# Splitting 192 features as 128 and 64 rows, with the 64 in both halves of TensorE's array, in a 32-image tower

### What does this kernel compute?

```python
h = tokens(x)                                    # (32, 731, 192)
n = layernorm(h)                                 # block 1: state-space block
xn = n * rsqrt(mean(n * n) + eps) * w_norm
x_in, z = split(xn @ w_in)                       # 192 -> 2 x 384
u = silu(causal_conv4(x_in) + conv_b)
h = h + n + (scan(u, ...) * silu(z)) @ w_out
xt = layernorm(h)                                # block 2: one of 8 experts
hid = gelu(einsum('td,edr->ter', xt, w1) + b1)   # 192 -> 8 x 64
h = h + (hid * onehot) @ w2 * route_prob_max     # router: 192 -> 64 -> 8
q, k, v = layernorm(h) @ w_qkv                   # block 3: 12 heads of 16, 192 -> 3 x 192
attn = softmax((q k^T / 4) * (1 - temperature * eye))
h = h + (attn v) @ w_proj + b_proj
h = h + tree_ffn(layernorm(h))                   # block 4: 21 nodes
```

### What does the change do?

The 192 features become a block of 128 rows and a block of 64 rows. Every tile that holds the 64-row block (`w_in`, `w_1`, `w_qkv`, `w_norm`, and the transposed `xTE` and `xTY`) holds it twice, in partitions 0 to 63 and 64 to 127. A feature-major job does the 128-row block for both column halves, then the 64-row block: the first column half from the lower rows and the second from the upper rows, into different banks. The value projection does the same over pairs of token tiles that lie in different banks. The transposes of the second block are made twice, as matmuls with the identity into columns 0 to 63 and 64 to 127 of the array. The router takes rows 0 to 127 and 0 to 63, without a second copy. The transposes of the tree block (`x4T`), the output projection and the rest keep 96 rows. Each changed job has one more semaphore increment, by itself, behind its wait.

```diff
-        w_in = sb("w_in", [KD, 2, 2 * DI])
+        w_in = sb("w_in", [128, 2, 2 * DI])
...
-        xTY = sb("xTY", [KD, 2, TW])
-        xTE = sb("xTE", [KD, 2, TW])
+        xTY = sb("xTY", [128, 2, TW])
+        xTE = sb("xTE", [128, 2, TW])
...
+                def load_split(dst, src):
+                    load(dst[:, 0], src[0:128])
+                    load(dst[0:64, 1], src[128:D])
+                    load(dst[64:128, 1], src[128:D])
...
-                    a.activation(xTE[:, m, :], pv.flat(job)[0:KD, 0:TW], ACT.Copy).then_inc(pv.free(job), 1)
+                    a.activation(xTE[:, m, :], pv.flat(job)[:, 0:TW], ACT.Copy).then_inc(pv.free(job), 1)
...
+            def split_features(pv, job, n, w, cols, x, c_terms=()):
+
+                t.wait_ge(pv.free(job), pv.vacant(job))
+                t.sem_inc(waits_apart, 1)
+                for lhsT, rhs in [(w[:, 0, cols], x[:, 0, :])] + list(c_terms):
+                    for c in range(2):
+                        t.matmul(pv.slot(job)[0:n, c, 0:CW], lhsT=lhsT, rhs=rhs[:, c * CW:(c + 1) * CW],
+                                 start=rhs.shape[0] == 128, stop=False)
+                for c in range(2):
+                    rows = slice(64 * c, 64 * c + 64)
+                    ins = t.matmul(pv.slot(job)[0:n, c, 0:CW], lhsT=w[rows, 1, cols], rhs=x[rows, 1, c * CW:(c + 1) * CW],
+                                   start=False, stop=True)
+                ins.then_inc(pv.full(job), 1)
+
+            def split_tokens(pv, job, j0, nj, x, w, cols):
+
+                t.wait_ge(pv.free(job), pv.vacant(job))
+                t.sem_inc(waits_apart, 1)
+                for first in range(2):
+                    pair = range(first, nj, 2)
+                    for k in range(2):
+                        for j in pair:
+                            rows = slice(64 * (j // 2), 64 * (j // 2) + 64) if k else slice(0, 128)
+                            ins = t.matmul(pv.slot(job)[:, j // 2, D * (j % 2):D * (j % 2) + D],
+                                           lhsT=x[rows, k, 128 * (j0 + j):128 * (j0 + j) + 128], rhs=w[rows, k, cols],
+                                           start=k == 0, stop=k == 1)
+                ins.then_inc(pv.full(job), 1)
...
             def transposes(pv, name, src, ready, first):
...
                     t.wait_ge(pv.free(job), pv.vacant(job))
+                    t.sem_inc(waits_apart, 1)
                     for j in range(NT):
+                        o = pv.flat(job)[:, 128 * j:128 * j + 128]
                         if m == 0:
                             t.wait_ge(ready, first + j + 1)
                             t.sem_inc(waits_apart, 1)
-                        ins = t.transpose(pv.flat(job)[0:KD, 128 * j:128 * j + 128], src[:, j, KD * m:KD * m + KD], ident[:, :])
+                            ins = t.transpose(o, src[:, j, 0:128], ident[:, :])
+                        for r0 in (0, 64) if m else ():
+                            ins = t.matmul(o[r0:r0 + 64], lhsT=src[:, j, 128:D], rhs=ident[:, :], start=True, stop=True,
+                                           tile_position=(0, r0))
                     ins.then_inc(pv.full(job), 1)
...
-                    feature_major(pv, f"xz{m}", 128, [(w_in[:, k, 128 * m:128 * m + 128], xTE[:, k, :]) for k in range(2)])
+                    split_features(pv, f"xz{m}", 128, w_in, slice(128 * m, 128 * m + 128), xTE)
...
-                    token_major(pv, f"v{q}", j0, nj, [(xTY[:, k, :], w_qkv[:, k, 2 * D:3 * D]) for k in range(2)])
+                    split_tokens(pv, f"v{q}", j0, nj, xTY, w_qkv, slice(2 * D, 3 * D))
...
-                        ins = t.matmul(pv.slot("route")[:, 0, E * j:E * j + E], lhsT=xTY[:, m, 128 * j:128 * j + 128],
-                                       rhs=w_route[:, m, :], start=m == 0, stop=m == 1)
+                        rows = slice(0, 128 >> m)
+                        ins = t.matmul(pv.slot("route")[:, 0, E * j:E * j + E], lhsT=xTY[rows, m, 128 * j:128 * j + 128],
+                                       rhs=w_route[rows, m, :], start=m == 0, stop=m == 1)
...
-                    feature_major(pv, f"hid{m}", 128, [(w_1[:, k, 128 * m:128 * m + 128], xTY[:, k, :]) for k in range(2)],
-                                  [(shut_e[:, m, :], hotT[:, :])])
+                    split_features(pv, f"hid{m}", 128, w_1, slice(128 * m, 128 * m + 128), xTY, [(shut_e[:, m, :], hotT[:, :])])
...
-                        feature_major(pv, f"{'qk'[w]}{m}", KD, [(w_qkv[:, k, col:col + KD], xTY[:, k, :]) for k in range(2)])
+                        split_features(pv, f"{'qk'[w]}{m}", KD, w_qkv, slice(col, col + KD), xTY)
```

More of the change, by code:

```diff
@@ L359, in tower @@
         w_out = sb("w_out", [128, ND, D])
-        w_route = sb("w_route", [KD, 2, E])
+        w_route = sb("w_route", [128, 2, E])
         b_route = sb("b_route", [128, E])
-        w_1 = sb("w_1", [KD, 2, E * R])
+        w_1 = sb("w_1", [128, 2, E * R])
         b_1 = sb("b_1", [128, 4])
@@ L366, in tower @@
         shut_e = sb("shut_e", [2 * E, 4, 128], BF16)
-        w_qkv = sb("w_qkv", [KD, 2, 3 * D])
+        w_qkv = sb("w_qkv", [128, 2, 3 * D])
         self_w = sb("self_w", [KD, 2, H])
@@ L464, in tower @@
         b_tok = x15[0:FP, 0:D]
-        w_norm = ers[0:KD, 0, 0:2]
+        w_norm = ers[:, 0, 0:2]
         scr_qk = nc.dram_tensor("scr_qk", (2, 3, D, T2), BF16).ap()
@@ L497, in _ @@
                 load(misc[0:KD, 536:548], ap["L1_attn_temperature"].rearrange("h a b -> (h a b)").partition_broadcast(KD))
-                load(w_in[:, :, :], ap["L0_attn_w_in"].rearrange("(m p) n -> p m n", p=KD))
-                load(w_norm, ap["L0_attn_w_norm"].rearrange("(m p) -> p m", p=KD), slow=True)
+                load_split(w_in, ap["L0_attn_w_in"])
+                load_split(w_norm, ap["L0_attn_w_norm"])
                 load(conv_w[:, :, :], ap["L0_attn_conv_w"].rearrange("(m p) k -> p m k", p=128))
@@ L510, in _ @@
                 load(w_out[:, :, :], ap["L0_attn_w_out"].rearrange("(m p) n -> p m n", p=128))
-                for k in range(2):
-                    load(w_1[:, k, :].rearrange("p (e r) -> p e r", e=E),
-                         ap["L0_ffn_w1"].rearrange("e (k p) r -> p k e r", p=KD)[:, k])
+                load_split(w_1[:, :, :].rearrange("p k (e r) -> p k e r", e=E), ap["L0_ffn_w1"].rearrange("e h r -> h e r"))
                 load(b_1[:, :], ap["L0_ffn_b1"].rearrange("e r -> (e r)").rearrange("(m p) -> p m", p=128), slow=True)
                 load(w_2[:, :, :], ap["L0_ffn_w2"].rearrange("e r n -> (e r) n").rearrange("(m p) n -> p m n", p=128))
-                load(w_qkv[:, :, :], ap["L1_attn_w_qkv"].rearrange("(m p) n -> p m n", p=KD))
+                load_split(w_qkv, ap["L1_attn_w_qkv"])
                 load(w_pr[0:KD, :, :], ap["L1_attn_w_proj"].rearrange("(m p) n -> p m n", p=KD))
@@ L613, in _ @@
                 v.wait_ge(s_setup_t, 2)
-                v.tensor_copy(w_route[:, :, :].rearrange("p m n -> p (m n)"), PS[0:KD, 5, 0:2 * E])
+                v.tensor_copy(w_route[:, 0, :], PS[:, 5, 0:E])
+                v.tensor_copy(w_route[0:64, 1, :], PS[0:64, 5, E:2 * E])
                 v.tensor_tensor(b_route[:, :], misc[:, 528:536], PS[:, 6, 0:E], ALU.add)
@@ L648, in _ @@
                 for m in range(2):
-                    t.matmul(PS[0:KD, 5, m * E:(m + 1) * E], lhsT=s15[0:R, m * KD:(m + 1) * KD],
+                    t.matmul(PS[0:128 >> m, 5, m * E:(m + 1) * E], lhsT=s15[0:R, 128 * m:128 * m + (128 >> m)],
                              rhs=misc[0:R, 128:136], start=True, stop=True)
@@ L1147, in y2_scalar @@
                     a.wait_ge(pv.full(job), pv.filled(job))
-                    a.activation(xTY[:, m, :], pv.flat(job)[0:KD, 0:TW], ACT.Copy).then_inc(pv.free(job), 1)
+                    a.activation(xTY[:, m, :], pv.flat(job)[:, 0:TW], ACT.Copy).then_inc(pv.free(job), 1)
                 yield "rexp"
@@ L1732, in _, with feature_major @@
         def _(t):
-            def feature_major(pv, job, n, terms, c_terms=()):
+            def feature_major(pv, job, n, terms):
                 t.wait_ge(pv.free(job), pv.vacant(job))
                 for c in range(2):
-                    both = list(terms) + list(c_terms)
-                    for k, (lhsT, rhs) in enumerate(both):
+                    for k, (lhsT, rhs) in enumerate(terms):
                         ins = t.matmul(pv.slot(job)[0:n, c, 0:CW], lhsT=lhsT, rhs=rhs[:, c * CW:(c + 1) * CW],
-                                       start=k == 0, stop=k == len(both) - 1)
+                                       start=k == 0, stop=k == len(terms) - 1)
+                ins.then_inc(pv.full(job), 1)
[22 more added lines that the diff above has]
+                                           start=k == 0, stop=k == 1)
                 ins.then_inc(pv.full(job), 1)
@@ L1761, in transposes, with transposes_x4 @@
                             t.sem_inc(waits_apart, 1)
```

(17 more changed lines are left out.)

### What did one profiled run look like?

The page is one execution under the profiler, slowest core; times in us unless marked ns, Lnnn a source line. Parts: engine busy times, 40 slices in busy tenths (PEclk is TensorE's granted clock), DMA queues, the critical chain, the costliest instruction groups (busy, mean ns, idle before and its releaser), DMA issues.

```text
span 8444.3 us, 128971 instructions
## 1 busy us (share of the span) xinstructions
PE 7410.8 (88%) x44631; PEld 4512.5 (53%) x44631; DVE 5668.8 (67%) x10828; ACT 3950.7 (47%) x5076; POOL 1129.1 (13%) x951
## 2 busy tenths in 40 slices
PE   6995788899888888888998888888889989888887
PEld 6994455555555555455555555555445555555554
DVE  1004577767777777777777777777777777777777
ACT  0001255555454555555555444555555554544554
POOL 2222111101111111111110111111111010111111
PEclk9886699989998898889989998898899998998998
DMA  3331111111111111111111111111111111111111
GB/s 85 90 91 30 30 37 28 36 34 37 31 30 37 29 32 37 37 37 28 34 37 37 28 33 37 27 34 37 37 31 34 34 37 35 30 33 37 27 34 36
DMA packets 259665, 316.89 MB, mean 38 GB/s; under 512 B 32657, under 2 KB 246906, under 8 KB 258852
## 3 DMA queue, kind: packets, MB, share of 16 engines
q1 hardware_dynamic: 258852, 306.76, 15.2%
HBM read 193.24 MB, written 131.91 MB: 39 GB/s over the span
## 4 chain that ended last, share of the span: by engine, by line
PE 55%; DVE 19%; issue 8%; ACT 8%; POOL 1%; DVEq 0%; DMA 0%; ACTq 0%; SPq 0%; PEld 0%; POOLq 0%; PEldq 0%
PE PS L1739 17%; PE PS L1982 12%; PE PS L1748 8%; PE PS L1927 7%; ACT big L1236 4%; DVE smax L1667 3%; DVE decays L1327 3%; PE PS L1762 2%; PE PS L1836 2%; PE PS L1985 2%; DVE decays L1326 1%; DVE gated L1335 1%; DVE gated L1334 1%; PE PS L1866 1%; PE PS L1906 1%
## 5 line engine op out<-in xcount | busy, mean ns | idle before, releaser
L1667 DVE TENSOR_REDUCE smax<-PS 128x1 f32<-128x732 f32 (+1 forms) x2338 | 2110.4, 913 | 1082.9 <-PE PS L1985 876.4
L1236 ACT ACTIVATE big<-PS 128x732 f32<-128x732 f32 (+1 forms) x2304 | 1784.9, 778 | 2248.4 <-PE PS L1985 1464.3
L1982 PE MATMUL PS<-big 96*128 96x366 bf16 (+3 forms) x9284 | 2324.0, 349 | 533.0 <-DVE smax L1667 318.5
L1982 PEld LDWEIGHTS PS<-big 96*128 96x128 bf16 (+3 forms) x9284 | 869.3, 110 | 1818.3 <-DVE smax L1667 529.9
L1985 PE MATMUL PS<-negbig,identb 128*128 128x128 bf16 (+4 forms) x5416 | 1201.3, 223 | 0.0
L1927 PE MATMUL PS<-big,V 128*17 128x366 f32 (+1 forms) x9248 | 1056.5, 536 | 97.2 <-issue 72.2
L1985 PEld LDWEIGHTS PS<-negbig,identb 128*128 128x128 bf16 (+1 forms) x5416 | 590.8, 109 | 199.6 <-issue 64.6
L972 POOL TENSOR_SCALAR V<-Vn 128x384 f32<-128x384 f32 x98 | 95.2, 972 | 3904.6 <-ACT Vn L1139 3494.7
L1739 PE MATMUL PS<-xTE,w_in 96*128 96x366 f32 x1632 | 558.0, 489 | 24.2 <-DVE x L1361 11.2
L1739 PEld LDWEIGHTS PS<-xTE,w_in 96*128 96x128 f32 x1632 | 314.5, 198 | 229.0 <-issue 22.0
L1739 PE MATMUL PS<-xTY,w 96*128 96x366 f32 x1056 | 404.9, 507 | 8.5 <-ACT hotT L1154 8.5
(11 more groups left out here) (264 smaller groups left out, 10854.3 us busy)
## 6 DMA issues: line engine op xcount, KB each, us to landing
big<-scr_qk SPq DMA_DIRECT2D x1188, 91.5 KB, 3.3
scr_qk<-decays SPq DMA_DIRECT2D x132, 411.8 KB, 3.4
big<-in_x SPq DMA_DIRECT2D x34, 588.0 KB
scr_h<-hY SPq DMA_DIRECT2D x33, 576.0 KB, 2.8
hX<-scr_h SPq DMA_DIRECT2D x32, 576.0 KB, 3.7
scr_emb<-scr_tok SPq DMA_DIRECT2D x32, 546.8 KB
inner<-scr_emb SPq DMA_DIRECT2D x34, 480.0 KB
out<-hX SPq DMA_DIRECT2D x33, 480.0 KB
```

The costliest lines, as they stand in the source:

```text
L1236: a.activation(halves(PT[0:w, GH * (n % 2) + hh, :]), pv.wide(job, w), ACT.Exp).then_inc(pv.free(job), 1)
L1667: v.tensor_reduce(smax[0:w, hd, j:j + 1], pv.wide(job, w), AX.XY, ALU.max).then_inc(pv.free(job), 1)
L1982: ins = t.matmul(pv.slot(job)[0:w, c, 0:CW], lhsT=left[0:n_rows, 128 * j:128 * j + w], rhs=right[0:n_rows, c0:c0 + CW], start=True, stop=l ...
```

### How fast was the old version?

| | before |
|---|---|
| time, median of 3 runs | 8431.28 us (8427.99 to 8443.08) |
| the profiled execution's own time | 8446.32 us |
| its span | 8444.3 us |
| TensorE matmuls busy | 7410.8 us (88%) |
| VectorE busy | 5668.8 us (67%) |
| ScalarE busy | 3950.7 us (47%) |
| TensorE's mean granted clock | 0.89 of full speed |
| TensorE busy from 4000 to 6000 us | 1794.67 of 2000.00 us |

### What was expected?

TensorE was taken to bound the kernel (55% of the chain): 326 and 38 us removed, 90 us added by transposes, net 274 us, of which 70%, 190 us, reaches the end, giving 8240 us, range 8150 to 8360 us.

### What happened to the run time?

New time over old: 1.007, so slower.

The changed kernel takes 8488.67 us (median of 5 runs, 8472.03 to 8517.63) against 8431.28 us before: ratio 1.007, 95% interval 1.0044 to 1.0097. It is slower by 57 us, where 190 us less was forecast; the measured time lies above the whole of the forecast range (8150 to 8360 us).

What follows compares the result with a forecast made beforehand.

Steps and rivals of the forecast that it cites:

- The direction: Whole kernel: faster at 0.85, within 0.2% at 0.04, slower at 0.11; loop order and transfers stay.
- The overlap of the row halves: Feature-major jobs: row tiles writing different banks overlap, eight passes cost as six, removing 326 us of 1305.0 us.
- The row on which the forecast leaned: Attention product: eight passes of 366 columns in four column tiles take 0.81 us, taken as showing that separate tiles overlap.
- The value projection: Value projection: the row split removes a quarter of its 153.2 us, 38 us.
- The transposes: Three of five transposes per body make their second block twice, 24 passes for 6 transposes: 90 us added.
- The share that reaches the end: End time: 70% of 274 us gets through, 190 us, as score products wait longer for VectorE's maxima.
- the TensorE sum: TensorE work: 364 us removed, 90 us added by transposes, net 274 us less.
- The strongest rival in the prediction: Row halves do not overlap, nothing is removed, transposes add 90 to 150 us: about 8530 us; slower had 0.11.
- Its milder form: Row halves overlap by half, giving a time near 8340 us; no separate chance given.
- 364 us: TensorE work removed in all: 326 us from feature-major jobs and 38 us from the value projection.

### Why was the prediction wrong?

**The direction: a branch got slow, and it was not in the sum.** The forecast added up TensorE's work and said that the order of the loop and the transfers stay; the price of a jump in TensorE's program stood in the sum at nothing. The main cause of the slower result is that price. The changed jobs make TensorE's program longer, from 5754 to 6058 instructions as compiled, and that moved the branch that jumps over the tail steps from 236 to 28 instructions behind a multiple of 256. There it is reached before the block of code with its target has been fetched: its median time rose from 0.353 to 3.608 us, and it was slow in 31 of the 32 turns of the loop. Idle time in front of the group behind it, the output projection of the state-space block, rose from 47.2 to 151.3 us, and that group also ran slower (277.3 us busy against 256.5 us in the changed kernel without the stall), at a mean granted clock of 0.75 behind the slow branches against 0.83 there. With 48 idle semaphore increments ahead of its loop, which put the branch at the same 28, the kernel before took 8518.15 us in place of 8431.98 us. With 80 of them, which put it at 108, the changed kernel took 8393.79 us in place of 8488.67 us. So some 95 us of the result are the position of code and nothing that the change computes; without it the change gains about 0.5%. The Trainium skill, Runtime: NRT & Kernel Launch, section Instruction fetch mechanics, says that code comes in 16 KiB blocks of 256 instructions, and that a taken branch whose target is not in the current window of two pages waits for a fetch. The traces agree: 16 KB packets, and a branch of 0.45 us where the packet starts 2.8 us ahead of it and of 2.7 to 3.9 us where it starts behind it. The target, 259 instructions on, lies in the very next block in all of these kernels, so what counted here is whether that block had been asked for in time.

**The overlap of the row halves: right mechanism, two thirds of the size.** The prediction took each feature-major job (the products of the transposed features with `w_in`, `w_1`, and `w_qkv` for q and k) from eight passes down to six, a quarter of 1305.0 us, 326 us. With each instant counted once these jobs fell from 1299.4 to 1089.7 us, by 210 us (216 us with the expert masks' passes, which stand in the same jobs). The halves do run together: the two first passes of a pair start 7 ns apart, at 4111.448 and 4111.455 us in the trace of the changed kernel, and with both column halves on the lower rows it took 8600.16 us in place of 8393.79 us, 206 us more. But a job loses about 0.1 us three times. In a steady row of 128-row passes one starts every 0.307 us. In the job at 4110 us, from the last of them to the first 64-row pass it is 0.398 us, from the first pair to the second 0.412 us, and from there to the next job 0.400 us. Two of the three are changes of tiling, the middle one is not. The weights of the first pair are not loaded behind a running pass, as they are elsewhere: the first 64-row load starts at 4111.447 us, together with its matmul. The Trainium skill, TensorEngine Tiling (Array Packing), section Key Properties, says that changing the tiling mode, not just the tile, drains TensorE. The first and the last of these gaps agree with it, and so does the router below, with 0.09 us for each change. The row on which the forecast leaned, the attention product in four column tiles, already showed that such an overlap is not full: its eight passes take 0.74 us from the first to the next instruction (4068.92 to 4069.66 us), where two passes of 0.307 us would be 0.61 us.

**The value projection: wrong sign.** Minus 38 us was forecast, plus 24 us came (153.2 to 177.1 us). Its first job, four token tiles, stayed the same, 2.70 to 2.75 us at full clock. Its second has two token tiles in one bank, so both took the lower rows, nothing overlapped, and it changes tiling for each: it went from 1.40 to 2.08 us. That was to be read in the diff (`64 * (j // 2)` with `nj` of 2).

**The router: left out of the sum.** The router, which picks an expert for each token, has the same number of passes, but it alternates 128 and 64 rows: it rose from 2.60 to 3.76 us a turn at full clock, and from 102.0 to 132.1 us of busy time. Ordering it by row block gave 0.93 us a turn back, and the kernel took 8339.55 us in place of 8393.79 us.

**The transposes: right.** Making the second block twice was forecast at 90 us more. The transposes' busy time rose from 199.5 to 294.6 us, by 95 us, and doing the second block once in the changed kernel without the stall took 55 us off the end (8338.66 us in place of 8393.79 us).

**The share that reaches the end: the number met by luck.** 70% was assumed, with longer waits for VectorE's maxima as the reason. Of about 280 us of overlap 206 us reached the end, 74%, but what held the rest back was not a wait: TensorE's idle time is 1113 us with the overlap and 1108 us without it. The rest of its work ran slower with the overlap, at a granted clock of 0.901 against 0.911. The waits of the score products for the maxima did grow from the kernel before, 318.5 to 374.2 us, but they are 361.3 us with nothing overlapped too, so the shorter blocks are not the main reason; which it is stays open.

So the TensorE sum, minus 274 us in the forecast, is minus 216, plus 24, plus 30, plus 95 us: minus 67 us, a quarter of the forecast (all of TensorE's busy time fell by 80 us). So the stall is not the only miss: without it the changed kernel is 38 us faster than before, not 190 us, and its 8393.79 us still lie above the forecast range of 8150 to 8360 us. At full clock the changed blocks are 1.3 us a turn shorter in sum. Four projection jobs went from 2.50 to 2.21 us each in the mean, a double one from 5.02 to 4.50, two pairs of q and k jobs from 4.97 to 4.35 each and the experts' from 13.44 to 10.61; the three losses take the rest back. The granted clock was 0.898 to 0.902 in the runs without the stall against 0.889 to 0.893 in the runs of before beside them. How the 38 us divide between the two was not separated.

The strongest rival in the prediction, that nothing overlaps, is refuted; it named the right side (8530 us) for a cause that is not there. Its milder form, overlap by half at 8340 us, left out the 70%: half of 364 us less 90 us is 92 us, and 70% of that gives 8367 us. That is nearer to the 8394 us of the kernel without the stall than the forecast is.

### What carries over to other kernels?

A change to an unrolled loop changes where its branches lie, and a taken branch is worth looking up by itself (0.35 or 3.6 us here): before a small loss is put down to the work that was changed, move the code by some idle instructions ahead of the loop, on the old kernel and on the new one. Row halves of the array pay only where several passes follow in one tiling; count the changes of tiling (about 0.1 us each here), group passes by row block, and look at every short or odd-sized job for the case in which both halves fall on the same rows or bank. When busy times of groups are added up, ask whether the groups overlap: the router's two groups sum to 157.5 us and are 132.1 us.

### What did the hardware show that was not expected?

- The jump over the tail costs 0.35 us or 3.6 us by its position alone; in between, 1.26 to 1.37 us when the fetch started 1.1 to 1.25 us ahead. Each of the 54 slow jumps of two kernels (31 in the changed one, 23 in the moved kernel before) ends 2.3 to 2.8 us after the start of a 16 KB packet. The branch at the end of the loop, which goes back 2900 to 3100 instructions, has a median of 3.6 us in both kernels.
- With the branch 28 instructions behind the 256-instruction boundary, the fetch of the next block had started ahead of it in 12 of 32 turns of the moved kernel before and in one turn of the changed one. What starts it is open, and it is not the crossing alone: with the branch 108 instructions behind, the boundary is crossed some 19 us ahead of it, and the last packet started about 18 us ahead in 28 turns, 9 us ahead in three and 2.8 us ahead in one.
- The two float32 passes of a matmul in one row half run beside those of the other half although they stand in turn in the program: first passes 7 ns apart (4111.448, 4111.455 us), second passes 7 ns apart (4111.860, 4111.867 us).
